# Reordering the in-order queues of a software-pipelined attention stage: SyncE, VectorE and GpSimd

**Trace summary.** How to read it: one execution, slowest core, us unless ns; L and a number is a source line. 1 busy time by engine, 2 the same in 40 slices (tenths; PEclk the granted TensorE clock), 3 DMA queues, 4 the chain that set the end, 5 groups by cost and what they waited for, 6 DMA issues and landing times. The chain is left out here.

```text
span 789.2 us, 20832 instructions
## 1 busy us (share of the span) xinstructions
PE 579.8 (73%) x7096; PEld 463.5 (59%) x7097; DVE 478.6 (61%) x1271; ACT 349.6 (44%) x734; POOL 430.3 (55%) x512
## 2 busy tenths in 40 slices
PE   6347688777677766668675103999999999999991
PEld 3234466555455544456453102999889898988771
DVE  1236777877686867687764130566666666764762
ACT  1023454455345455444442101755565456655560
POOL 5023346666777566774765501146656566566653
PEclk9757787788788788897786555999999999999996
DMA  6332433234444234443211148023323332233311
GB/s 208 100 86 67 122 110 103 74 102 116 115 121 109 69 94 115 115 119 103 56 47 45 33 126 256 5 40 55 52 44 42 52 53 42 34 42 49 43 22 20
DMA packets 77181, 63.26 MB, mean 80 GB/s; under 512 B 38967, under 2 KB 72200, under 8 KB 76712
## 3 DMA queue, kind: packets, MB, share of 16 engines
q1 hardware_dynamic: 49128, 27.22, 13.3%
q0 software_dynamic: 14224, 11.95, 10.1%
q10 hardware_dynamic: 13744, 22.95, 9.3%
HBM read 36.28 MB, written 17.54 MB: 68 GB/s over the span
## 5 line engine op out<-in xcount | busy, mean ns | idle before, releaser
L1102 PE MATMUL HP<-xh,W1H 128*128 128x256 f16 (+1 forms) x464 | 119.8, 260 | 1.6 <-DVE xl L1253 0.8
L1103 PE MATMUL HP<-xl,W1H 128*128 128x256 f16 (+1 forms) x464 | 118.8, 258 | 0.0
L1104 PE MATMUL HP<-xh,W1L 128*128 128x256 f16 (+1 forms) x464 | 118.8, 258 | 0.0
L381 POOL DMA_INDIRECT slots<-XR,slotu x64 | 94.1, 1470 | 29.1 <-issue 28.5
L1117 PE MATMUL OP<-W2H,hh 128*128 x392 | 106.8, 273 | 0.3 <-issue 0.2
L1119 PE MATMUL OP<-W2H,hl 128*128 x392 | 106.8, 273 | 0.0
L1118 PE MATMUL OP<-W2L,hh 128*128 x392 | 106.8, 273 | 0.0
L1342 POOL TENSOR_TENSOR xb<-X,b2s 128x512 f32<-128x512 f32 (+1 forms) x29 | 30.1, 1040 | 125.4 <-DVE r L1272 99.0
L1161 ACT ACTIVATE hf<-HP,b1s 128x256 f32<-128x256 f32 (+1 forms) x232 | 88.3, 431 | 22.8 <-PE HP L1104 22.8
L1264 DVE TENSOR_TENSOR hl<-hf,hh 128x512 f16<-128x512 f32 (+1 forms) x116 | 72.6, 634 | 28.6 <-ACT hh L1171 28.2
L1354 POOL DMA_INDIRECT out<-y,du x49 | 81.4, 1661 | 13.1 <-issue 11.5
(11 more groups left out here) (194 smaller groups left out, 1556.7 us busy)
## 6 DMA issues: line engine op xcount, KB each, us to landing
stg<-in_w ACTq DMA_DIRECT2D x32, 512.0 KB, 6.5
X<-slots SPq DMA_DIRECT2D x20, 258.0 KB, 2.7
KA<-qkhl SPq DMA_DIRECT2D x96, 41.2 KB
QA<-qkhl SPq DMA_DIRECT2D x96, 41.2 KB
out<-HR SPq DMA_DIRECT2D x16, 128.0 KB
W2L<-in_patch_t SPq DMA_DIRECT2D x6, 288.0 KB, 8.5
H<-in_txt SPq DMA_DIRECT2D x16, 91.0 KB
HR<-in_txt SPq DMA_DIRECT2D x16, 91.0 KB
```

What stands on the lines that cost most here:

```text
L381: nc.gpsimd.indirect_dma_start(out=a["slots"], out_offset=bass.IndirectOffsetOnAxis(ap=slotu[0:n, half, c:c + 1], axis=0), in_=XR[0:n, hal ...
L1102: mm(out, wh, xh[:, par, k, 0:n], start=(k == 0), stop=False)
L1103: mm(out, wh, xl[:, par, k, 0:n], start=False, stop=False)
L1104: ins = mm(out, wl, xh[:, par, k, 0:n], start=False, stop=(k == KD - 1))
```

**Starting point.**

| what | value |
|---|---|
| time, median of 3 | 790.6 us |
| profiled execution: time, span | 790.88 us, 789.2 us |
| 60 to 440 us of the span (attention rounds): PE, DVE, ACT, POOL busy | 266.91, 271.18, 176.91, 233.52 us of 380 |
| 60 to 440 us: granted TensorE clock | 0.80 |
| 470 to 789 us (experts): PE busy, granted clock | 283.34 us of 319, 0.94 |
| 440 to 470 us (between): PE busy | 0.94 us of 30 |
| POOL L381, the scatter of rows into `slots`: busy, count, mean | 94.1 us, x64, 1470 ns |
| ACT XR L501 (the copy of the rows to be scattered) waited for the scatter's DMA, 60 to 440 us | 38.9 us in 14 times |

**Computes.**

```python
h = jnp.concatenate([cls, patches @ W + b, txt], axis=1)          # 16 x 165 x 256
h = h + attn(layernorm(h), W_qkv, W_o)                            # rotary positions, causal
h = h + moe(layernorm(h), router_w, w1, b1, w2, b2, gamma, beta)

# attn
Q, K = apply_rope(Q), apply_rope(K)
scores = jnp.where(causal, Q @ K.T / sqrt(16), -inf)
out = (softmax(scores) @ V) @ W_o.T

# moe
gate_vals, gate_idx = top_k(x @ router_w, 2); gate_w = softmax(gate_vals)
out = gelu(x @ w1[e] + b1[e]) @ w2[e] + b2[e]
res = x + out
y = sum over the chosen e of gate_w * (normalize(res) * gamma[e] + beta[e])
```

**Modification.** On SyncE the copy of the last third of the queries moves ahead of the maxima's transfers, and the loads of `H` move ahead of the store of `HR`. On VectorE the first maxima move ahead of the rotation, the low half of the output (`o_low`) goes behind both, the first norm's statistics go behind the second maxima, the turned maxima go ahead of the residual with its second norm, and the softmax sums' reciprocal goes behind the first low half of the weights. On GpSimd the scatter is split by halves of the image: the two transfers of the first 128 rows go ahead of the root of the second norm, the two of the other 37 behind it. No instruction is added or taken away.

```diff
 # SyncE
-                    spread_keys(b)
-                    spread_queries(b, par, 0)
+                    spread(b, par)              # keys, then all three parts of the queries
                 if there(b - 1):
                     move_maxima(b - 1, 1 - par)
-                if there(b):
-                    spread_queries(b, par, 1)
-                if there(b - 3):
-                    store_h2(b - 3)
                 if there(b + 2) and there(b):
                     await_(sp, "xn_ok", b + 2)
                     load_rows(H, b + 2, s["h_in"])
+                if there(b - 3):
+                    store_h2(b - 3)
 # GpSimd
                     select_tail(b - 2)
+                if there(b - 4):
+                    scatter(b - 4, 0)
                 if there(b - 3):
                     rsqrt(mv2, rs2, nm2, nb2, "2", b - 3)
                 if there(b - 4):
-                    scatter(b - 4)
+                    scatter(b - 4, 1)
 # VectorE
+                if there(b - 1):
+                    maxima(b - 1, 0)
+                if there(b):
+                    rotate(b)
                 if there(b - 3):
                     o_low(b - 3)
-                if there(b):
-                    rotate(b)
                 if there(b - 1):
-                    maxima(b - 1, 0)
+                    maxima(b - 1, 1)
                 if there(b + 1) and there(b):
                     norm1_stats(b + 1)
-                if there(b - 1):
-                    maxima(b - 1, 1)
                 if there(b - 4):
                     choose(b - 4, link2)
                 if there(b - 1):
@@
                 if there(b - 4):
                     place(b - 4, link)
+                if there(b - 1):
+                    maxima_turned(b - 1, 1 - par)
                 if there(b - 3):
                     residual(b - 3, link3)
-                if there(b - 1):
-                    maxima_turned(b - 1, 1 - par)
                 if there(b + 1) and there(b):
                     x_low(b + 1, 1 - par)
-                if there(b - 2):
-                    o_sums(b - 2)
                 if there(b):
                     w_low(b, 0)
                 if there(b - 2):
+                    o_sums(b - 2)
                     o_norm(b - 2)
                 if there(b):
                     w_low(b, 1)
```

More of the change, by code:

```diff
@@ L241, in spread_one @@
                     sp.dma_start(dst[2 * slot + two:P:8, :, 0:S], src[:, two, q, :]).then_inc(s["qk_in"], 16)
-            def spread_keys(b):
-                keys = KA[:, b % 3]
+            def spread(b, par):
+                keys, queries = KA[:, b % 3], QA[:, par]
                 sp.wait_ge(s["hi_ok"], b + 1)
@@ L250, in spread_keys @@
                 spread_one(keys, 1, qkl, 1)
-            def spread_queries(b, par, low):
                 await_(sp, "st_ps", 8 * (b - 1))
[L254 to L258, removed]
+                spread_one(queries, 0, qkh, 0)
+                spread_one(queries, 1, qkh, 0)
+                spread_one(queries, 2, qkl, 0)
             def move_maxima(b, par):
@@ L373, in gates @@
                 nc.gpsimd.tensor_tensor(XR[:, :, 1, D:D + 1], XR[:, :, 0, D:D + 1], ed[:, :, :], ALU.mult).then_inc(s["row_ok"], 1)
[L375 to L383, removed]
+            def scatter(b, half):
+                if half == 0:
+                    wait_apart(pool, s["row_ok"], b + 1, s["cleared"])
+                    pool.wait_ge(s["x2b_ok"], b + 1)
+                    pool.wait_ge(s["slot_ok"], b + 1)
+                n = (P, TAIL)[half]
+                for c in range(2):
+                    nc.gpsimd.indirect_dma_start(
+                        out=a["slots"], out_offset=bass.IndirectOffsetOnAxis(ap=slotu[0:n, half, c:c + 1], axis=0),
+                        in_=XR[0:n, half, c, :], in_offset=None).then_inc(s["scattered"], 16)
             rsqrt(mv1, rs1, nm1, nb1, "1", 0)
```

**Predicted.** A chain of waits between TensorE, VectorE and SyncE's queue was taken to bound the attention rounds. Saving 30 us over 13 rounds, less 4 for partial work, gave 790.6 - 26 = 764.6, predicted as 765 us, range 748 to 784.

**After the run.** Faster: a run takes 4.1% less time than it did.

The changed kernel takes 758.43 us (median; 755.81 to 761.19) against 790.89 us before. The ratio is 0.9588, with a 95% interval of 0.9534 to 0.9643. The profiled execution has a span of 759.5 us and a granted clock of 0.839; it took 761.19 us.

The account below looks back on a forecast made before the run.

Parts of the forecast that it names:

- two waits in the attention rounds: TensorE's 2.04 us for the last query copies and VectorE's 2.67 us for H, claimed removable, 4.5 us a round together.
- the sum: Attention stage: 30 us saved over 13 rounds, less 4 for rounds with partial work, so 790.6 - 26 = 764.6 us.
- The length of the new round: Attention round: last transposed scores end some 2.3 us earlier, giving a round of about 20.6 us.
- the part that stays: TensorE's output projection, said to stand still between the third and the last scores; no size of its own.
- the term for the partly filled rounds: Attention rounds with partial work: 4 us taken off the 30 us saving.
- The step on GpSimd's scatter: Second norm's root waits for two scatters, about 2 us, claimed covered by ScalarE's 2.44 us wait for the normalized output.
- The place of the loads and of the statistics: H loads ahead of the store, statistics behind the second maxima: VectorE's 2.67 us wait for H should go.

**Why the prediction was right, and where it was not.**

The prediction was 765 us, with a range of 748 to 784 us; measured were 758.43 us, 32 us less than before.

**The main cause is that two waits in the attention rounds were taken away together, most of it by VectorE's new order.** TensorE waited for the last query copies and VectorE for the rows `H` of the next image. In the stretch from 60 to 410 us of the span these were 22.6 and 36.0 us before and 8.1 and 2.6 us after. A round took 23.2 us on average before and 21.2 us after, and in 12 full rounds 24.0 of the 29.7 us between the two profiled executions came off. The granted clock of these rounds was about the same, 0.80 and 0.79. The two waits do not add up, because they lie behind one another in the same round. With the query copies moved alone TensorE's wait for them fell to 2.6 us, but its wait for VectorE's maxima rose from 7.7 to 20.6 us, VectorE's wait for `H` stayed at 24.3 us and only 8 us came off. With VectorE's new order alone both waits fell, to 7.2 and 8.7 us, and 19 us came off (ratio 0.9706).

**The total came near partly by luck.** The prediction had the moved transfers and VectorE's new order bring 26 us, and the split of the scatter nothing. With all of the change except the split the two waits were small (9.0 us and none), but only 15 us came off: 773.45 us, a ratio of 0.9807 (0.9738 to 0.9877). That is no better than VectorE's order alone, so the transfers moved on SyncE showed no gain on top of it while the scatter was whole. The split, which had no term in the sum, brought the ratio to 0.9588. So 11 us were missing in the one and some 17 us came unforeseen from the other. Even without the split the time would have lain in the range, so the range alone does not bear out the mechanism. Whether VectorE's order and the split reach this time without SyncE's part was not tried.

**The length of the new round was right.** The prediction followed one round to about 20.6 us. Seven of the 12 full rounds take 20.0 to 20.6 us and one 19.0 us, and with ScalarE's weight loads issued later ten rounds in a row took 20.5 us. In the round looked at VectorE sets the length: it runs without a gap except for 2.19 us in which it waits for the last scores, and those stand behind TensorE's output projection. The prediction named that projection as the part that stays.

**The sum was 6 us short, and the term for the partly filled rounds had the wrong sign.** The prediction took 26 us off: 30 for 13 full rounds, less 4 for rounds with partial work. Between the two profiled executions 24.0 us came off in 12 full rounds, 3.6 us at the end of the stage, 1.3 us at its start and 0.8 us behind it. So the full rounds gave slightly less than forecast, 2.0 us each instead of 2.3, and the partly filled rounds gave instead of costing. The full rounds fell short because two of the 12 took 24.1 and 24.7 us and two more 21.7 and 22.2 us.

**The step on GpSimd's scatter was wrong.** The prediction took the two scatters ahead of the second norm's root as a cost that is covered. That much holds: ScalarE's wait for the second norm's root rose from 12.2 to 48.8 us (from 60 to 410 us) without a loss that shows. But the split was also a gain: 0.9807 (0.9738 to 0.9877) without it against 0.9588 (0.9534 to 0.9643) with it. What the prediction had not looked at is the other side of the scatter. ScalarE may copy the next image's rows only when the last ones have landed. That wait was 41.1 us in all without the split and 19.9 us with it; in the last two rounds of the stage it was 7.0 to 7.4 us without the split and 4.4 to 4.7 us with it. The end of the stage took 66.9 us with it and 70.8 us without. On the old kernel the split alone gave a ratio of 0.9951 (0.9899 to 1.0003), though the same wait fell from 46.3 to 25.0 us there; so other waits ended last. The medians with and without the split lie 15.0 us apart, some 17 us by the ratios. The two profiled executions lie only 9.5 us apart: 3.9 us at the end of the stage, 4.1 us in 12 rounds and 1.8 us at the start, less 0.3 us behind it. One of them is the slowest of its kernel and the other the fastest, which makes up the difference to 15.0 us. Why the 12 rounds got shorter is not shown.

**The place of the loads and of the statistics was overrated.** The prediction had the wait for `H` go because the loads run ahead of the store and the statistics behind the second maxima. With the statistics put back the kernel took 759.55 us (ratio 0.961), with the store put back ahead of the loads 758.2 us (ratio 0.9632). So beside the rest of the change neither is needed. Both put back together was not tried, so it is not shown that each makes up for the other.

**A cost was missed.** The prediction put the move of the `HR` stores behind the loads of `H` at nothing. There the stores (128 KB and 37 KB) go out just ahead of ScalarE's two weight loads of 512 KB, or together with them. SyncE reloads `HR` only when both stores have landed, and in its program this stands ahead of the next key copies. SyncE's queue waited 81.4 us for these landings, against 27.1 us before (60 to 410 us). The rows of SyncE's queue in one of the long rounds (start, length):

```profile
297.36 0.32 SPq L267 DMA_DIRECT2D out<-HR  x1
307.24 0.23 SPq L234 DMA_DIRECT2D HR<-in_cls  x1
307.51 0.30 SPq L235 DMA_DIRECT2D HR<-pe_rows  x1
307.85 1.07 SPq L236 DMA_DIRECT2D HR<-in_txt  x1
308.97 0.26 SPq L237 DMA_DIRECT2D HR<-in_txt  x1
309.32 3.79 SPq L241 DMA_DIRECT2D KA<-qkhl  x6
313.16 5.11 SPq L241 DMA_DIRECT2D QA<-qkhl  x6
```

ScalarE's rows of the same time:

```profile
297.66 0.35 ACTq L469 DMA_DIRECT2D stg<-in_w  x1
298.04 0.89 ACTq L474 DMA_DIRECT2D stg<-in_w  x1
```

The second store was issued at 297.4 us and the reload started at 307.24 us, so the key copies went out at 309.3 us and the round took 24.7 us. With all but the split of the scatter, three rounds in a row of about 22 us had their key copies directly behind such a reload, 7.4 to 9.2 us after the second store. With the weight loads issued 2 us later the longest release was 7.6 us and none of the 12 rounds takes over 21.5 us, but its time (754.84 us, ratio 0.9588 with 0.9531 to 0.9645) is not shown to be lower. Most of its releases still took 5.1 to 6.3 us. In the kernel before, the weight loads started as far behind the second store (2.1 to 3.4 us, here 2.2 to 3.3 us) and the releases took 3.3 to 4.9 us. With the store put back ahead of the loads of `H` they took 3.3 to 4.8 us, the time was the same too, and a round of 23.8 us was left in which VectorE waited 3.3 us for `H`. So the longest delays may come from the weight loads, and the rest rather from the place behind the loads of `H`. Neither is proved by a timing, and the part of GpSimd's scatters, which run at the same time, was not tried. The Trainium skill, page "DMA: Bandwidth & Descriptors", section "Issuing engines are not separate DMA queues", says that transfers started by different engines run on the same 16 DMA engines and interleave. These rows are in line with it: the two stores of 165 KB in all share the time with 1 MB from another engine's queue and are seen as landed only after nearly 10 us.

**What to carry to other kernels.**

Where a round of a pipeline has two waits, take both from the timeline with their place in the round, and count a removed wait as a gain only down to the next one; moving one alone gave 8 us here where its row shows 22.6 us, and the next wait grew by 13 us. Run the change without each of its parts as well: here the part that was taken as free, the split, was worth some 17 us beside the others and at most a few alone. A transfer moved later in an in-order queue should be followed to whatever waits for its landing in the same queue, and read beside the large transfers of the other queues at that time. When an engine's job is split or moved, look also at who waits for its end (here ScalarE for the landed scatter), and look at the partly filled rounds, where another wait comes last than in the full ones.

**What the runs showed of the hardware.**

The release that follows a small store varied by a factor of three within one execution. From the issue of the second store of `HR` to the first reload it is 3.3 to 4.9 us in the kernel before and 3.3 to 10.7 us in the changed one, for the same two stores of 128 and 37 KB.

VectorE's cast of 128x4 numbers to `slotu` took 0.17 us in one round (228.26) and 0.82 us in the next (248.23). In the second, GpSimd's selection (`PTt`, 248.20 to 249.02) had begun just before it, and the two ended together. In the changed kernel's trace this holds for all 16 rounds: in 11 the selection began 0.02 to 0.09 us before the cast, which then took 0.78 to 0.85 us. In the other five it had not begun, and the cast took 0.17 us, also where the selection began 0.01 us after it (289.21). Whether the selection is the cause was not tried.
